# The down product of the experts: three fp32r passes over split halves, or one plain fp32 product

## The diff under test

The down product takes the loaded fp32 weights and the unsplit turned activations, and is one plain fp32 matmul per half of the inner dimension. GpSimd's splitting loop is gone, as are the low halves of the activations on VectorE; the third `rstd` stands behind the second.

```diff
...
@@ -458,19 +454,7 @@
                                pattern=[[1, E], [-1, E]], channel_multiplier=0).then_inc(before_made, 1)
             rstd_of(pool, 1)
             rstd_of(pool, 2)
-            pool.wait_ge(t_done, G * KT + 1)
-            pool.wait_ge(ld_dw, 32)
-            for e in range(E):
-                if e >= DS:
-                    pool.wait_ge(dn_done, e - DS + 1)
-                src, hi, lo = (w[:, i, :, :].rearrange("p a d -> p (a d)") for w, i in (
-                    (dww, e), (dw_hi, e % DS), (dw_lo, e % DS)))
-                pool.tensor_scalar(out=hi, in0=src, scalar1=1.0, scalar2=0.0, op0=ALU.mult,
-                                   op1=ALU.add).then_inc(dh_ready, 1)
-                pool.wait_ge(dh_ready, e + 1)
-                pool.tensor_tensor(out=lo, in0=src, in1=hi.bitcast(F32), op=ALU.subtract).then_inc(dl_ready, 1)
-                if e == 1:
-                    rstd_of(pool, 3)
+            rstd_of(pool, 3)
 
 
         @block.tensor
@@ -776,19 +760,19 @@
             def turn_acts(e):
                 pe.wait_ge(act_ready, e + 1)
                 if e >= 2:
-                    pe.wait_ge(al_ready, e - 1)
+                    pe.wait_ge(actT_ready, e - 1)
                 for a in range(2):
                     last = nc.tensor.transpose(a_bank[e % 2][0:IH, T * a:T * a + T], acts[:, e % AD, IH * a:IH * a + IH],
                                                ident[:, :])
                 last.then_inc(at_done, 1)
 
             def down(e):
-                pe.wait_ge(al_ready, e + 1)
-                pe.wait_ge(dl_ready, e + 1)
+                pe.wait_ge(actT_ready, e + 1)
+                if e == 0:
+                    pe.wait_ge(ld_dw, 32)
                 for a in range(2):
-                    last = halves_product(d_bank[:, 0:DM], (actT_hi[:, e % 2, a, :], actT_lo[:, e % 2, a, :]),
-                                          (dw_hi[:, e % DS, a, :], dw_lo[:, e % DS, a, :]),
-                                          e == 0 and a == 0, e == E - 1 and a == 1)
+                    last = nc.tensor.matmul(d_bank[:, 0:DM], actT[:, e % 2, a, :], dww[:, e, a, :],
+                                            start=(e == 0 and a == 0), stop=(e == E - 1 and a == 1))
                 last.then_inc(dn_done, 1)
 
             for e in range(E + TL + 1):
@@ -992,8 +976,8 @@
                     act.wait_ge(at_done, i + 1)
                     if i >= 2:
                         act.wait_ge(dn_done, i - 1)
-                    nc.scalar.activation(flat(actT_hi[:, i % 2, :, :]), a_bank[i % 2][0:IH, 0:2 * T],
-                                         ACT.Copy).then_inc(ah_ready, 1)
+                    nc.scalar.activation(flat(actT[:, i % 2, :, :]), a_bank[i % 2][0:IH, 0:2 * T],
+                                         ACT.Copy).then_inc(actT_ready, 1)
                 if e < E:
                     act.wait_ge(gu_done, e + 1)
                     if e >= 2:
@@ -1277,20 +1261,13 @@
             dve.wait_ge(lg_exp, 1)
             link(nc.vector.scalar_tensor_tensor(out=top[:, :], in0=rank[:, :], scalar=float(TOP_K), in1=ex[:, :],
                                                 op0=ALU.is_lt, op1=ALU.mult))
-            for e in range(E + TL):
-                if e >= TL:
-                    i = e - TL
-                    dve.wait_ge(ah_ready, i + 1)
-                    nc.vector.tensor_tensor(out=flat(actT_lo[:, i % 2, :, :]), in0=a_bank[i % 2][0:IH, 0:2 * T],
-                                            in1=flat(actT_hi[:, i % 2, :, :]).bitcast(F32),
-                                            op=ALU.subtract).then_inc(al_ready, 1)
-                if e < E:
-                    dve.wait_ge(silu_done, e + 1)
-                    if e >= AD:
-                        dve.wait_ge(at_done, e - AD + 1)
-                    nc.vector.scalar_tensor_tensor(out=acts[:, e % AD, :], in0=silu_g[:, e % 2, :],
-                                                   scalar=top[:, e:e + 1], in1=gu_bank[e % GU][:, I:2 * I],
-                                                   op0=ALU.mult, op1=ALU.mult).then_inc(act_ready, 1)
+            for e in range(E):
+                dve.wait_ge(silu_done, e + 1)
+                if e >= AD:
+                    dve.wait_ge(at_done, e - AD + 1)
+                nc.vector.scalar_tensor_tensor(out=acts[:, e % AD, :], in0=silu_g[:, e % 2, :],
+                                               scalar=top[:, e:e + 1], in1=gu_bank[e % GU][:, I:2 * I],
+                                               op0=ALU.mult, op1=ALU.mult).then_inc(act_ready, 1)
                 if e == LL:
                     link(nc.vector.tensor_reduce(out=lstat[:, 2:3], in_=top[:, :], axis=AX.X, op=ALU.add))
                     link(nc.vector.reciprocal(out=lstat[:, 3:4], in_=lstat[:, 2:3]))
```

More of the change, by code:

```diff
@@ L51, in perceiver_layer @@
     PT = 3
-    WS, DS = 5, 3
+    WS = 5
     EW = 2
@@ L148, in perceiver_layer @@
     xmT_lo = at("xmT_lo", [P, DA, T], 44, F32R)
-    actT_hi = at("actT_hi", [IH, 2, 2, T], 45, F32R)
-    actT_lo = at("actT_lo", [IH, 2, 2, T], 32, F32R)
+    actT = at("actT", [IH, 2, 2, T], 45)
     GU_AT = (16, 23, 164, 171, 178)
@@ L153, in perceiver_layer @@
     gu_lo = [at(f"gu_lo{i}", [P, DA, 2 * I], kb + 3.5, F32R) for i, kb in enumerate(GU_AT)]
-    dw_hi = at("dw_hi", [IH, DS, 2, DM], 117, F32R)
-    dw_lo = at("dw_lo", [IH, DS, 2, DM], 123, F32R)
     x3 = at("x3", [T, DM], 162)
@@ L270, in perceiver_layer @@
     vo_done, voT_ready, y_done, y_added = map(sem, ("vo_done", "voT_ready", "y_done", "y_added"))
-    xT_out_a, xT_out_v, s1_ready, xh_ready, xl_ready, gh_ready, gl_ready, ah_ready, al_ready, dh_ready, dl_ready = map(sem, (
-        "xT_out_a", "xT_out_v", "s1_ready", "xh_ready", "xl_ready", "gh_ready", "gl_ready", "ah_ready", "al_ready",
-        "dh_ready", "dl_ready"))
+    xT_out_a, xT_out_v, s1_ready, xh_ready, xl_ready, gh_ready, gl_ready, actT_ready = map(sem, (
+        "xT_out_a", "xT_out_v", "s1_ready", "xh_ready", "xl_ready", "gh_ready", "gl_ready", "actT_ready"))
     xT_turned, pr_done, clip_done, sig_done, oo_ready, ooT_done, ooT_ready, mo_done = map(sem, (
```

## The computation

```python
# x [1, 128, 256]; gate_proj, up_proj [16, 256, 224]; down_proj [16, 224, 256]
scores = softmax(einsum('bsh,eh->bse', x, router_w) + expert_bias)
top_w, top_idx = top_k(scores, 4)
top_w = top_w / sum(top_w)
g = einsum('bsh,khe->bske', x, gate_proj)
u = einsum('bsh,khe->bske', x, up_proj)
act = silu(g) * u
out = einsum('bske,keh->bskh', act, down_proj)
x = x + sum over the four chosen experts of out * top_w
```

## Where the time went without the edit

| what | value |
|---|---|
| device time, median of 3 | 265.67 us (265.67 to 265.78) |
| the profiled execution: its own time, its span | 265.74 us, 264.0 us |
| busy in the span: PE, DVE, ACT, POOL | 249.3, 188.7, 163.1, 78.5 us |
| chain that ended last, 200 to 264 us: POOL dw_lo, POOL dw_hi | 30.2%, 20.8% |
| POOL dw_lo (L471), 14 of them from 215 us on: mean | 1629 ns |
| POOL dw_hi (L468), 14 of them from 215 us on: mean | 1014 ns |
| DVE gu_lo (L1153): shortest, median, longest | 1073, 1090, 2047 ns |
| DVE acts (L1291), DVE actT_lo (L1284): mean | 438, 421 ns |
| ACT gu_hi (L899), silu_g (L1001), actT_hi (L995): mean | 959, 354, 385 ns |
| granted TensorE clock, 205 to 255 us; 260 to 264 us | 1.00; 0.50 |

### Its profile

How to read it: one execution, slowest core, us unless ns; L and a number is a source line. 1 busy time by engine, 2 the same in 40 slices (tenths; PEclk the granted TensorE clock), 3 DMA queues, 4 the chain that set the end, 5 groups by cost and what they waited for, 6 DMA issues and landing times.

```text
span 264.0 us, 4265 instructions
## 1 busy us (share of the span) xinstructions
PE 249.3 (94%) x1315; PEld 203.0 (77%) x1315; DVE 188.7 (71%) x501; ACT 163.1 (62%) x497; POOL 78.5 (30%) x141
## 2 busy tenths in 40 slices
PE   6999999999999999999999999999998799997783
PEld 5766868788888888888888888888885549977673
DVE  0875776888887777768859786676587966996731
ACT  3676987578877666675626766475577348764230
POOL 3720372340133000260000000000002631999993
PEclk9999999999999999999999999999999999999996
DMA  6999201644761341344441440399998000000000
GB/s 204 393 376 352 54 0 58 268 160 164 253 220 27 140 164 22 139 160 161 118 178 67 161 159 4 116 379 328 261 278 309 4 0 0 1 4 0 0 2 20
DMA packets 21351, 37.66 MB, mean 143 GB/s; under 512 B 2369, under 2 KB 17745, under 8 KB 18897
## 3 DMA queue, kind: packets, MB, share of 16 engines
q1 hardware_dynamic: 21184, 37.13, 42.0%
q10 hardware_dynamic: 144, 0.26, 0.3%
HBM read 37.12 MB, written 0.26 MB: 142 GB/s over the span
## 4 chain that ended last, share of the span: by engine, by line
PE 73%; POOL 17%; DVE 4%; issue 3%; DMA 1%; ACT 1%; POOLq 1%; DVEq 0%; ACTq 0%
PE bank L613 11%; PE bank L508 11%; PE bank L510 10%; PE bank L509 10%; POOL dw_lo L471 7%; PE bank L633 6%; PE bank L631 6%; PE bank L632 6%; POOL dw_hi L468 5%; PE bank L550 3%; PE bank L672 2%; PE bank L490 2%; DMA ctx_sb<-in_ctx 1%; PE bank L660 1%; PE bank L761 1%
## 5 line engine op out<-in xcount | busy, mean ns | idle before, releaser
L911 ACT ACTIVATE pT_hi<-bank 128x512 fp32r<-128x512 f32 x63 | 37.2, 596 | 38.6 <-PE bank L613 38.6
L1165 DVE TENSOR_TENSOR pT_lo<-bank,pT_hi 128x512 fp32r<-128x512 f32 x63 | 43.4, 690 | 24.0 <-ACT pT_hi L911 23.2
L1121 DVE CUSTOM_DVE_ANT_0 prob<-bank,rbc 128x512 f32<-128x512 f32 x64 | 43.1, 684 | 1.6
L930 ACT ACTIVATE bank<-bank 128x128 f32<-128x128 f32 x128 | 34.1, 268 | 13.6 <-PE bank L510 13.2
L613 PE MATMUL bank<-ident,prob 128*128 128x128 f32 x256 | 38.4, 272 | 0.0
L613 PEld LDWEIGHTS bank<-ident,prob 128*128 128x128 f32 x256 | 31.5, 140 | 8.2 <-DVE pT_lo L1165 0.5
L1104 DVE BATCH_NORM_STATS2 bn<-bank 128x6 f32<-128x128 f32 x128 | 28.5, 284 | 12.1 <-PE bank L510 12.0
L631 PE MATMUL bank<-pT_hi,ctx_hi 128*128 128x512 f32 (+1 forms) x65 | 30.5, 470 | 0.0
L863 ACT ACTIVATE prob<-prob,nmax 128x2048 f32<-128x2048 f32 x15 | 30.0, 1999 | 0.0
L322 POOL TENSOR_TENSOR rstd<-mv,mhalf 128x1 f32<-128x1 f32 x4 | 2.2, 556 | 91.6 <-DVE mv L1027 91.6
L508 PE MATMUL bank<-wk_hi,ctxT_hi 128*128 128x512 f32 x64 | 28.1, 439 | 0.0
(11 more groups left out here) (178 smaller groups left out, 490.3 us busy)
## 6 DMA issues: line engine op xcount, KB each, us to landing
rbc<-rk_rows SPq DMA_DIRECT2D x16, 1024.0 KB, 4.7
dww<-in_L_ffn_down_proj SPq DMA_DIRECT2D x2, 1792.0 KB, 17.1
guw<-in_L_ffn_gate_proj SPq DMA_DIRECT2D x4, 672.0 KB, 6.6
guw<-in_L_ffn_up_proj SPq DMA_DIRECT2D x4, 672.0 KB, 8.0
wq_sb<-in_L_xattn_Wq SPq DMA_DIRECT2D x1, 2048.0 KB, 10.6
wo<-in_L_xattn_Wo SPq DMA_DIRECT2D x1, 2048.0 KB, 18.0
ctx_sb<-in_ctx SPq DMA_DIRECT2D x4, 256.0 KB, 4.5
wv<-in_L_xattn_Wv SPq DMA_DIRECT2D x1, 1024.0 KB, 12.5
```

What stands on the lines that cost most here:

```text
L911: nc.scalar.activation(pT_hi[:, m % PT, :], t_bank[m % 2][:, :], ACT.Copy).then_inc(hi_done, 1)
L930: last = nc.scalar.activation(kj, kj, ACT.Square, accum_out=ssq[:, g, j, t:t + 1])
L1121: nc.vector.tensor_tensor_reduce(out=prob[g % 2][:, j, c0], in0=s_bank[n % 3][:, :], in1=rbc[h % 2][:, c0], scale=1.0, scalar=-3.0e38, op0 ...
L1165: nc.vector.tensor_tensor(out=pT_lo[:, m % PT, :], in0=t_bank[m % 2][:, :], in1=pT_hi[:, m % PT, :].bitcast(F32), op=ALU.subtract).then_in ...
```

## A guess before measuring

GpSimd's splits bound the experts, then TensorE would: start 217.73 us, 16 steps of 2.29 us to 254.4 us, plus 0.2 and 2.64 us, span 257.2 us; with 0.3 us kept, 265.67 - 6.5 = 259.2 us, range 258.0 to 261.0 us.

## Measured

The edit saved 2.5% of the run time.

The changed kernel takes 259.51 us in the median (257.8 to 259.8, 4 runs); the kernel before took 265.73 us beside it (265.67 to 266.1, 4 runs). The ratio is 0.975, with a 95% interval of 0.9706 to 0.9794. The profiled execution took 259.8 us with a span of 258.1 us, against 265.74 and 264.0 us before.

A forecast was written before the change was run, and what follows sets the result against it.

The forecast's parts named there:

- the wait for GpSimd's splits: Experts, from 224.6 us on: GpSimd's two splits per expert, 2.64 us, are the chain of waits, which the change removes.
- The new pace: Experts after the change: TensorE sets the pace, a step being 2.15 - 0.72 + 0.86 = 2.29 us.
- the plain down product: Each expert step on TensorE: two plain fp32 products of 256 columns, four records at 0.215 us, 0.86 us.
- the 0.3 us that the prediction kept back: Allowance on the whole time for TensorE's switches between the two kinds of product: 0.3 us.
- VectorE and ScalarE stayed below the step: Experts: ScalarE needs 1.70 us and VectorE 1.53 us a step, both below TensorE's 2.29 us.
- a term that was mis-sized: Ahead of the experts: VectorE's gate product, 1.07 us against its twin's 0.41 us, takes 0.65 us off the start.
- The start itself: First expert matmul: the experts start at 218.38 - 0.65 = 217.73 us.
- The end: After the experts: the last matmul's end adds some 0.2 us and the output keeps its 2.64 us.
- The fall of TensorE's clock: Experts: clock 0.50 for half of them, eight steps of 4.58 us, about 277.5 us; slower overall had chance 0.02.

## Afterwards

### Why the prediction was right

**The main cause: the wait for GpSimd's splits is gone.** The experts fell from 42.98 us to 37.11 us. With the splits put back and waited for, the experts took 41.40 us and the kernel 264.2 us; with the same splits put back and waited for by nothing, they took 37.15 us and the kernel 261.2 us. The two differ in the wait alone: 4.25 us of the 5.87 us. The kernels' times are only 3.0 us apart: the last unread split ends the second kernel about 0.5 us later, its attention ended 0.3 us later, and the rest lies between executions. With the three passes kept and the splits of thirteen experts left out (its output is not the layer's), the experts fell by 7.58 us, to 35.40 us.

The remaining 1.6 us of the 5.87 us are two differences between the kernel before and the one with the splits waited for. GpSimd's run of splits was 1.2 us shorter, and one split fewer lay fully beside a low half of the gate and up weights on VectorE and grew from 0.6 to 1.5 us by it. And the last product took 1.12 us instead of 1.64 us, at a granted clock of 1.00 instead of 0.50; with the three passes kept it took 0.99 us at 1.00, so these 0.5 us are the clock's and not the passes'. That clock is not the same in every execution: of 13 executions of the kernel before, six had a mean granted clock of 0.998 or 0.999 and a median of 264.7 us. Against those the changed kernel gains about 5.2 us and not 6.2 us.

**The new pace.** The prediction said that TensorE would set it, with 2.29 us a step, 0.86 us of them for the plain down product. Measured 2.31 us, of which the down product is 0.86 to 0.87 us. The size of a plain product, read ahead of time from the gated block's own fp32 products (0.215 us for each record of 256 columns), held to 0.01 us. The 0.02 us more in each of 16 steps is the size of the 0.3 us that the prediction kept back for changing between the two kinds of product; that it is spent on the change is not shown. The Trainium skill (FP8 and Floating Point Precision, TensorE Precision Notes) says that true fp32 is four passes through the array. The trace comes near it: 0.87 / 2 = 0.43 us for one product of 256 columns against 0.12 us for one fp32r pass of the same columns, 3.6 times.

**The plain product is the slower one.** It takes 0.15 us more of TensorE in each step than the three passes (0.87 against 0.72 us). With the passes kept and only three experts' weights split, the step was 2.16 us and the experts took 35.40 us, less than the changed kernel's 37.11 us. The change pays because it exchanges the wait for GpSimd for 0.15 us of TensorE a step, not because the product is quicker. VectorE and ScalarE stayed below the step, as predicted; even with GpSimd's unread splits beside it, VectorE did not hold TensorE back.

**Ahead of the experts: a term that was mis-sized.** The prediction took 0.65 us off, for VectorE's gate product of 1.07 us beside a twin of 0.41 us. The stretch from the statistics of x1 to the first expert matmul lost 18.11 - 17.06 = 1.05 us. Read piece by piece: the first `gg` brought about 0.48 us, since part of its delay had been hidden behind TensorE's product of z, and two more operations that the prediction did not look at brought 0.29 us each: the normalisations `xn` and `xm`, 0.7 us long before and 0.41 us after, since GpSimd starts a split just as they run in the kernel before. With the splits put back unread, the 1.04 us came back. The Trainium skill (SBUF — State Buffer, Who interferes with whom) states that GpSimd contends with a VectorE instruction that has two SBUF inputs or is in a 2-port mode, which `tensor_scalar` can enter, and not with one that has at most one SBUF input outside such a mode. The traces agree: `gg` (two SBUF inputs) and `xm` (one tensor, SBUF to SBUF) grew, and `zc`, read from PSUM, took 0.41 to 0.42 us in both kernels. The low half of the activations, with one input from PSUM, kept its 0.42 us beside a split that kept its 0.62 us.

**The start itself moved the other way.** The prediction put the first expert matmul at 217.73 us; it was at 218.30 us. The attention, which the change does not touch, ended 0.97 us later than in the trace before. A second trace of the kernel before ended it 0.51 us later than the first did, and the kernel with three passes and most splits left out ended it 1.00 us later. In all seven traces the difference is there by the product of q, at 15.4 to 16.5 us, before any instruction that the change touches; its cause stays open. The predicted 259.2 us is thus near the measured 259.5 us partly by luck: 0.40 us too little gain in the gated block stands against 0.97 us of attention that no row could show and about 0.3 us in the experts, and the median lies 0.3 us under the 259.8 us of the profiled execution, whose parts these are.

**The end.** The output was to keep 2.64 us behind VectorE's last operation; it took 2.69 us. The fall of TensorE's clock, which the prediction named as the strongest way to end slower, did not come: the granted clock was 1.00 in all stretches of the experts, and TensorE had no gap in them.

### What to carry to other kernels

When an engine off the main path prepares operands in a cheaper format, compare its time per step with that of the whole step: here GpSimd's 2.6 us of splitting held up a TensorE step of 2.15 us, and leaving the preparation out paid although the product became 0.15 us a step longer. The price of the plain product can be read from any product of the same kind elsewhere in the trace, by starts that follow each other and not by durations. And when an engine's work is removed, look at every operation that the other engine had beside it, not only at the one whose length stands out: here GpSimd's splits lengthened two normalisations of VectorE as well as the gate product.

### What the runs showed of the hardware

- GpSimd and VectorE lengthen each other's operations. In the kernel before, GpSimd's `dw_lo` took 1.27 us alone and up to 2.29 us beside VectorE's `gu_lo`, its `dw_hi` 0.62 us and up to 1.50 us; `gu_lo` took 1.08 us alone and up to 2.05 us. Either of the two can be the one that grows: a `dw_lo` of 2.29 us began with a `gu_lo` that kept its 1.09 us, and the `gu_lo` of 2.05 us began beside a `dw_lo` that kept its 1.29 us. A low half of the activations (one input from PSUM, 0.42 us) beside a `dw_hi` lengthened neither.
- The last down product of the kernel before, behind a gap of 0.99 us, took 1.64 us at a granted clock of 0.50 (the lower of the two levels); the two down products ahead of it stood behind gaps of 0.39 and 0.77 us. With the plain product in its place and the splits waited for, behind a gap of 0.83 us, the granted clock was 1.00 and it took 1.12 us. The length of the last gap alone does not decide it: earlier in the kernel before, products behind gaps of 1.37 and 1.38 us ran at 1.00.
- TensorE's passes of 512 columns came 0.43 us apart in the first 10 us and 0.23 us apart soon after, about half and full pace, although the profile's granted clock reads 1.00 in each stretch of 5 us from the start. Between two traces of one program the product of q started 0.46 us later; 0.18 us of that is the start of the first such pass (7.97 and 8.15 us), and the rest is the moment of this change.
- The last work of an engine off the path can end the kernel: splits that nothing read made the span about 0.5 us longer, because the last one ended 2.5 us behind VectorE's last operation.
